# Weight units carried over by DMA transposes, and the first FFN tile placed inside the end of the attention phase

## The diff under test

Weight units no longer pass through TensorE: GpSimd and ScalarE split a unit into high and low parts as it lies, and one DMA transpose carries both parts into place in the next chunk. The rounds are 4, 5, 5, 5, 5, 5, 5 and 0 units, so that the last chunk has none. The magnitudes of the units go to PSUM banks 6 and 7 (0 and 1 in chunk 0) instead of a buffer in SBUF. The rows are normalised by ScalarE with a scale and a shift, where VectorE subtracted and multiplied. The chunks are written out instead of looped over. The two phases are one block: the first FFN tile is prepared in the last chunk, its gate and up products stand between the steps of the last chunk's normalising and out product, and the down weights are loaded during the last chunk. The FFN's banks for gate and up are (2, 3), (4, 5), (0, 1).

```diff
+    UNITS_OF = (4, 5, 5, 5, 5, 5, 5, 0)
...
+        parts = [bv_b[:].bitcast(f16), tiles.xhl[:].rearrange("p a d -> p (a d)"), parts2[:]]
...
-        raw = [sb(f"w_unit{n}", [P, 512], f32, ph) for n in range(4)]
-        wm = [sb(f"w_mag{n}", [P, 512], f32, ph) for n in range(2)]
...
+                def cross_unit(w):
+
+                    sp.wait_ge(s["w_lo"], w.u + 1)
+                    hl = parts[w.part][:, 0:2 * w.width]
+                    if w.down:
+                        dst = raw[w.slot][:].bitcast(f16)[:, 0:2 * w.width].rearrange("p (b n) -> p b n", n=P)
+                    else:
+                        c = w.tile * P + w.col * F
+                        dst = gate_up[:, :, :, c:c + P].rearrange("p h k n -> p (h k) n")
+                    sp.dma_start_transpose(dst, hl).then_inc(w_tr[w.part], 16)
+
+                def store_unit(w):
+                    sp.wait_ge(w_tr[w.part], 16 * crossings(w))
+                    hl = raw[w.slot][:].bitcast(f16)[:, 0:2 * w.width].rearrange("p (h k n) -> p h k n", h=2, n=P)
+                    for h in range(2):
+                        sp.dma_start(dn_rows[:, h, w.col * 4:w.col * 4 + w.width // P, w.tile * P:(w.tile + 1) * P],
+                                     hl[:, h, :, :]).then_inc(w_st[w.slot], 16)
+
+                def exchange(i):
+
+                    out_, in_ = units[i - 1] if i >= 1 else [], units[i]
+                    for n in range(len(out_) + 2):
+                        if n < len(out_):
+                            cross_unit(out_[n])
+                        if 1 <= n <= len(out_) and out_[n - 1].down:
+                            store_unit(out_[n - 1])
+                        if 2 <= n < len(in_) + 2:
+                            if n - 2 < len(out_) and out_[n - 2].down:
+                                sp.wait_ge(w_st[n - 2], 16 * stores(out_[n - 2]))
+                            load_unit(in_[n - 2])
+                    for w in in_[len(out_):]:
+                        load_unit(w)
...
+                    exchange(i)
+                    p = i % 2
+                    sp.wait_ge(s["nl_ok"], i + 1)
                     sp.dma_start(qs[p][3 * DK:3 * DK + 1, :, :], nh[:, :]).then_inc(s["nm_dma"], 16)
                     sp.dma_start(qs[p][3 * DK + 1:3 * DK + 2, :, :], nl[:, :]).then_inc(s["nm_dma"], 16)
                     if i < last:
-                        stack_q(*nxt(j, p))
+                        stack_q(i + 1)
+                    if i == last:
+                        sp.wait_ge(s["s_ps"], H * last)
+                        for w in every:
+                            if w.down:
+                                sp.wait_ge(w_st[w.slot], 16 * stores(w))
+                        rows.load_down(sp)
                     if i >= 1:
-                        store(*prev(j, p))
+                        store(i - 1)
                     if i == last:
-                        residual(j, p, False)
-                    if i >= 6:
-                        store_units(Round(j, p, i, i - 6))
-
-                def store(j, p):
-                    for t in range(TC):
-                        row = row_of(sp, j, p, t)
-                        sp.wait_ge(s["x1_ok"], count(j, p, TC, t + 1))
-                        sp.dma_start(x1_rows[bass.ds(row, P), :],
-                                     xr[:, t, :]).then_inc(s["x1_out"], 16)
-
+                        residual(i)
+                        tiles.transposed(sp, 0, 0, 0)
...
+                def unit_low(w):
+                    hl = parts[w.part]
+                    pool.wait_ge(s["w_hi"], w.u + 1)
+                    g.tensor_tensor(hl[:, w.width:2 * w.width], raw[w.slot][:, 0:w.width], hl[:, 0:w.width],
+                                    ALU.subtract).then_inc(s["w_lo"], 1)
...
+                    if i < last:
+                        pool.wait_ge(s["wn_ok"], i + 1)
+                        for w in here[0:3]:
+                            unit_scaled(w)
+                        if i + 2 <= last:
+                            norm_stats(i + 2)
+                        for w in here[3:]:
+                            unit_scaled(w)
+                        for w in here:
+                            unit_back(w)
+                    else:
+                        tiles.scaled(pool, 0, 0)
+                        tiles.rstd(pool, 0, 1)
+                        tiles.back(pool, 0, 0)
+                        tiles.low(pool, 0, 0, 0)
+                        residual(i)
...
-                        pe.wait_ge(s["of_ok"], count(j, p, HG, hg))
+                        pe.wait_ge(s["of_ok"], HG * i + hg)
+                    elif i == last:
+                        pe.wait_ge(tiles.s["xq_ok"], 1)
                     elif i >= 1:
-                        pe.wait_ge(s["on_ok"], count(*prev(j, p), HG, HG))
+                        pe.wait_ge(s["wq_q"], units[i][-1].u + 1)
...
-                def unit_transposed(rnd, n, where=None):
-
-                    u, slot, width = rnd.unit(n)
-                    if n >= 2 or rnd.index > last:
-                        if where is None:
-                            pe.wait_ge(s["wt_lo"], u - 1)
-                    pe.wait_ge(s["w_o"], u + 1)
-                    o = bank[slot if where is None else where]
-                    for k in range(width // P):
-                        m = nc.tensor.transpose(o[:, k * P:(k + 1) * P], raw[n][:, k * P:(k + 1) * P], ident[:])
-                    m.then_inc(s["wt_ps"], 1)
...
+                def attended(part):
+                    if part == 0:
+                        spread_sums(last, 0)
+                        spread_sums(last, 1)
+                    if part == 1:
+                        spread_sums(last, 2)
+                        spread_sums(last, 3)
+                    if part == 2:
+                        out_product(last, 0, TC)
+
                 pe.wait_ge(s["exp_ok"], H * NCH)
-                for hg in range(HG):
-                    spread_sums(NCH // 2 - 1, 1, hg)
-                out_product(NCH // 2 - 1, 1, last, 0, 1)
-                out_product(NCH // 2 - 1, 1, last, 1, 2)
-                for n in range(rnd.size):
-                    unit_transposed(rnd, n, 2 + n)
-                out_product(NCH // 2 - 1, 1, last, 2, TC)
+                for w in range(3):
+                    pe.wait_ge(w_tr[w], 16 * max(crossings(e) for e in every if e.part == w))
+                rows.tensor(pe, attended, s["x1_ok"], TC * NCH)
...
+                def normalise(i):
+                    act.wait_ge(s["shift_ok"], i + 1)
+                    for t in range(TC):
+                        a.activation(xc[:, t, :], xc[:, t, :], ACT.Identity, bias=shift[:, t:t + 1],
+                                     scale=rstd[:, t:t + 1]).then_inc(s["xn_ok"], 1)
...
+                def unit_magnitude(i, w):
+
+                    if w.slot >= 2:
+                        act.wait_ge(s["wq_q"], w.u - 1)
+                    elif i >= 1:
+                        act.wait_ge(s["on_ok"], HG * i)
+                    act.wait_ge(s["wq_a"], w.u + 1)
+                    b = bank[(6 if i >= 1 else 0) + w.slot % 2]
+                    a.activation(b[:, 0:w.width], raw[w.slot][:, 0:w.width], ACT.Abs, scale=GRID
+                                 ).then_inc(s["wq_m"], 1)
+
+                def unit_high(w):
+                    act.wait_ge(s["w_o"], w.u + 1)
+                    if crossings(w) >= 2:
+                        act.wait_ge(w_tr[w.part], 16 * (crossings(w) - 1))
+                    a.copy(parts[w.part][:, 0:w.width], raw[w.slot][:, 0:w.width]).then_inc(s["w_hi"], 1)
...
+                    if 1 <= i < last:
+                        for w in here[0:3]:
+                            unit_magnitude(i, w)
+                        if i + 2 <= last:
+                            normalise(i + 2)
+                        for w in here[3:]:
+                            unit_magnitude(i, w)
+                    elif i == last:
+                        act.wait_ge(s["on_ok"], HG * i)
+                        tiles.magnitude(act, 0, 0, 0, 6)
+                        tiles.centred(act, 0, 1, 1)
...
-                def normalise(j, p):
-                    dve.wait_ge(s["rstd_ok"], count(j, p, 1, 1))
-                    for t in range(TC):
-                        d.tensor_scalar(xc[:, t, :], xc[:, t, :], mean[:, t:t + 1], rstd[:, t:t + 1],
-                                        ALU.subtract, ALU.mult).then_inc(s["xn_ok"], 1)
...
-                def unit_low(rnd, n, where=None):
-                    u, slot, width = rnd.unit(n)
-                    o = bank[slot if where is None else where]
-                    if rnd.down:
-                        hl = raw[n][:].bitcast(f16)
-                        hi, lo = [hl[:, h * 512:h * 512 + width].rearrange("p (k n) -> p k n", n=P) for h in range(2)]
...
-                    dve.wait_ge(s["wt_hi"], u + 1)
```

(246 more changed lines are left out.)

1065 lines of the change are left out of this document (416 added, 649 removed).

## The program it belongs to

```python
def fp4_quant_dequant(x):
    shape = x.shape
    xb = x.reshape(shape[:-1] + (shape[-1] // BLOCK, BLOCK))
    scale = jnp.max(jnp.abs(xb), axis=-1, keepdims=True) / 6.0
    scale = jnp.maximum(scale, jnp.float32(1e-12))
    xn = xb / scale
    idx = jnp.searchsorted(_MID, jnp.abs(xn))
    q = _GRID[idx] * jnp.sign(xn) * scale
    return q.reshape(shape)
...
gate = fp4_linear(x, w_gate)
y = fp4_linear(x, w_up)
h = jax.nn.silu(gate) * y
return fp4_linear(h, w_down)
...
x = x + jnp.tanh(g_xattn[0]) * _L0_xattn_ref(_layernorm(x, axis=-1), ctx_512, ctx_512, ...)
x = x + jnp.tanh(g_ffn[0]) * _L0_ffn_ref(_layernorm(x, axis=-1), L0_ffn_w_gate, L0_ffn_w_up, L0_ffn_w_down)
```

## The kernel as it stood

| what | before |
|---|---|
| time, median of 3 runs | 1176.86 us (1175.13 to 1177.37) |
| the profiled execution | 1174.66 us, its span 1172.9 us |
| TensorE matmuls busy | 1067.8 us, 91% of the span |
| VectorE, ScalarE, GpSimd busy | 995.1, 445.4, 535.4 us |
| TensorE busy and granted clock, 300 to 360 us | 56.77 us, 1.00 |
| the same, 360 to 420 us | 43.14 us, 0.83 |
| the same, 420 to 450 us | 24.45 us, 0.90 |
| the same, 450 to 480 us | 22.14 us, 0.82 |
| the same, 480 to 500 us | 18.03 us, 1.00 |
| the same, 500 to 520 us | 19.90 us, 1.00 |
| rounding of a weight unit on VectorE, 180 to 400 us | 1004 ns and 712 ns |
| DMA transpose in the FFN, issue to landing | 2.7 and 2.8 us (medians) |
| one FFN tile on the chain | 14.26 us gate and up, 7.12 us down |

### One profiled run, no edit

One profiled execution on the slowest core, in us unless ns is written; L12 is line 12 of the kernel. 1 busy time (PEld: TensorE's weight loads), 2 busy tenths in 40 slices (PEclk: granted clock), 3 DMA queues, 4 the chain that ended last, 5 costly groups with the idle time before them and its releaser, 6 DMA issues.

```text
span 1172.9 us, 17474 instructions
## 1 busy us (share of the span) xinstructions
PE 1067.8 (91%) x5665; PEld 507.0 (43%) x5665; DVE 995.1 (85%) x2032; ACT 445.4 (38%) x738; POOL 535.4 (46%) x529
## 2 busy tenths in 40 slices
PE   5466999999999585899999999999999999999997
PEld 3141543544434231344444444444444444444443
DVE  4797989889889777689999899898998998988973
ACT  1324465555655343233333333333333333333331
POOL 5212645646455446154544444435445444354342
PEclk8877999999999788999999999999999999999999
DMA  5843254253252432533232332333233323322331
GB/s 206 260 172 92 97 176 127 75 188 102 107 152 56 141 109 77 191 86 88 80 81 81 94 87 73 82 87 87 70 85 94 81 76 85 87 79 76 78 91 48
DMA packets 192904, 123.20 MB, mean 105 GB/s; under 512 B 143961, under 2 KB 159073, under 8 KB 192609
## 3 DMA queue, kind: packets, MB, share of 16 engines
q1 hardware_dynamic: 192000, 121.67, 35.7%
q10 hardware_dynamic: 864, 1.05, 0.2%
HBM read 57.68 MB, written 19.66 MB: 66 GB/s over the span
## 4 chain that ended last, share of the span: by engine, by line
PE 68%; DVE 17%; issue 6%; POOL 3%; DMA 3%; ACT 2%; DVEq 0%; SPq 0%; ACTq 0%; POOLq 0%
PE bank L1486 36%; PE bank L1502 19%; DVE nm L932 5%; PE bank L567 3%; PE bank L642 2%; PE bank L646 2%; PE bank L620 2%; DVE st L894 1%; DVE w_unit L979 1%; PE bank L631 1%; PE bank L659 1%; DVE probs_out L937 1%; DVE am_gu L1000 1%; PE bank L544 1%; DVE xr L942 1%
## 5 line engine op out<-in xcount | busy, mean ns | idle before, releaser
L1486 PE MATMUL bank<-gate_up,qf 128*128 128x512 f16 (+1 forms) x2304 | 461.6, 361 | 3.6 <-DMA qf<-xhl 2.0
L1486 PEld LDWEIGHTS bank<-gate_up,qf 128*128 128x128 f16 x2304 | 225.2, 98 | 238.3 <-DMA qf<-xhl 2.4
L1502 PE MATMUL bank<-down_w,h_across 128*128 128x512 f16 x1056 | 234.8, 381 | 4.6 <-DMA h_across<-h_parts 4.5
L1438 POOL TENSOR_TENSOR h<-h,hsn 128x512 f32<-128x512 f32 (+1 forms) x96 | 93.2, 985 | 147.0 <-DVE hsn L1638 147.0
L1502 PEld LDWEIGHTS bank<-down_w,h_across 128*128 128x128 f16 x1056 | 103.5, 98 | 127.7 <-issue 7.3
L1542 ACT ACTIVATE bank<-h 128x512 f32<-128x512 f32 (+1 forms) x96 | 54.3, 566 | 235.6 <-DVE h L1612 235.6
L1446 POOL TENSOR_TENSOR h_parts<-h,h_parts 128x512 f16<-128x512 f32 (+1 forms) x96 | 101.8, 1074 | 0.0
L1533 ACT CAST h_parts<-h 128x512 f16<-128x512 f32 (+1 forms) x96 | 56.0, 583 | 102.5 <-POOL h L1438 102.5
L620 PE MATMUL bank<-woh,ohl 128*128 128x512 f16 x256 | 83.3, 392 | 11.1 <-DVE xr L942 8.3
L1593 DVE TENSOR_TENSOR h<-sg,bank 128x512 f32<-128x512 f32 (+1 forms) x96 | 61.1, 637 | 34.6 <-ACT sg L1525 34.5
L1276 POOL TENSOR_TENSOR xc<-xc,xs 128x512 f32<-128x512 f32 x32 | 34.3, 1072 | 107.6 <-DVE xc L1271 107.6
(11 more groups left out here) (172 smaller groups left out, 1684.0 us busy)
## 6 DMA issues: line engine op xcount, KB each, us to landing
xc<-in_x_dram SPq DMA_DIRECT2D x8, 1024.0 KB, 5.2
qs<-qh SPq DMA_DIRECT2D x64, 128.0 KB
xr<-in_x_dram SPq DMA_DIRECT2D x8, 1024.0 KB, 5.1
x_after_attention<-xr SPq DMA_DIRECT2D x32, 256.0 KB, 2.9
xc<-x_after_attention SPq DMA_DIRECT2D x32, 256.0 KB, 3.0
yr<-x_after_attention SPq DMA_DIRECT2D x32, 256.0 KB, 3.0
out_dram<-yr SPq DMA_DIRECT2D x32, 256.0 KB, 2.0
qs<-ql SPq DMA_DIRECT2D x32, 128.0 KB
```

The source lines that it names most:

```text
L1438: g.tensor_tensor(blocks(hb[p][:, a:b]), blocks(hb[p][:, a:b]), per_block(hsn[:, a // BLK:b // BLK], WIDE[c] // BLK), ALU.mult).then_inc(s ...
L1486: m = mm(bank[2 * c + half][:, 0:WIDE[c]], xt[:, a, :], w[:, kt, col:col + WIDE[c]], start=n == 0, stop=n == 3 * KT - 1)
L1502: m = mm(bank[7][:], across(ft, h), w[:, ft, :], start=ft == 0 and n == 0, stop=ft == FT - 1 and n == 2)
```

## A guess before measuring

It took attention to be bound by a chain alternating between VectorE and TensorE, the unchanged second phase by TensorE. Sum: 1176.9 - 12 (steady chunks) + 2 (chunk 0) - 30 (end of attention) = 1137 us, 8 times in 10 between 1112 and 1160.

## Timing with the edit

Run time stayed within half a per cent, down by 0.38%.

| | before | after |
|---|---|---|
| time, median (8 runs each) | 1175.89 us | 1172.42 us (1169.22 to 1173.43) |
| ratio, 95% interval | | 0.9962 [0.9953, 0.9971] |
| TensorE matmuls busy | 1067.8 us | 1059.8 us |
| VectorE busy | 995.1 us | 938.6 us |
| ScalarE, GpSimd busy | 445.4, 535.4 us | 465.3, 566.5 us |

VectorE lost 56 us of work and TensorE 8 us, and the kernel became 3.5 us faster. Every number is a difference of two starts; those of a steady chunk are means over chunks 1 to 5, which end with the `nl` of chunk 6.

A forecast was written before the change was run, and what follows sets the result against it.

The forecast's parts named there:

- Four transposes, 2.4 us of the chain, leave each of five steady chunks: 12 us.: Steady attention chunks: four TensorE transposes of weight units, 0.59 us each on the chain, go; 2.4 us a chunk, 12 us booked.
- VectorE is relieved of 5.2 us a chunk.: VectorE in a chunk: four subtractions and four normalising steps go, 5.2 us; waiting for the fifth unit's rounding eats much of it.
- Chunk 0 pays 2 us for two more units.: Chunk 0 of attention: four weight units instead of two, booked as plus 2 us.
- The end of attention gives 30 us: 24 of the 32 idle ones and 6 of transposes.: End of attention: weight rounds leave the last chunk, tile 0 fills gaps; 24 us TensorE idle and 6 us transposes saved.
- The crossings delay the row maxima on the queue: 1190 us: Shared DMA queue: five crossings push 13 us ahead of the maxima in six chunks; about 1190 us; slower overall given 0.07.

## Afterwards

### Why the prediction was wrong

The main cause: in the steady chunks (1 to 5) the work that was removed turned into waiting, and the fifth unit that was added came on top. The change took nine units out of the last chunk and the end of attention and put two into chunk 0, one into each steady chunk and two into chunk 6. With four units in every chunk instead, six of the 34 left out, the kernel took 1160.15 us instead of 1172.42 us, and 8.6 us of that came in the five steady chunks. The steady chunk was then 45.77 us, against 47.49 us with five units and 45.90 us before the change. In the five steady chunks of that four-unit kernel TensorE worked 8.5 us less than before the change and idled 7.9 us more. So most of what the end of attention won was paid for earlier.

- **"Four transposes, 2.4 us of the chain, leave each of five steady chunks: 12 us."** The step that failed. The five chunks became 8.0 us longer. The transposes were on the chain and did leave it: with as many units as before, the attend steps (TensorE's scores, weighted values and sums of each group of heads) fell from 10.98 to 9.48 us a chunk. But waits took their place, 0.7 us ahead of the attend steps and 0.7 us behind them, and the chunk kept 0.13 us of the booked 2.4. The prediction named the wait of the attend step for the fifth unit's rounding, and charged it only to VectorE's gain, not to TensorE's: the fifth unit adds a magnitude ahead of the exps and a rounding ahead of the attend step, and it cost 1.72 us a chunk, as much as its work on VectorE. With it the stretch from the row maxima to the first copy of the attend step grew from 13.73 to 16.25 us, and the one behind it fell by only 0.93 us. The diff also held two moves in VectorE's order that the prediction did not book. The first out-product step slid behind the row statistics; put back alone, it gave 4.7 us (1167.76 us). The scale steps of the next units slid ahead of the projection's input; what that cost was not tried apart.
- **"VectorE is relieved of 5.2 us a chunk."** True as work, and worth little as time: with as many units a chunk as before the change, the chunk was 0.13 us shorter than before. What VectorE no longer did, it spent waiting: over the whole run its idle time ahead of the attend copies rose from 28.8 to 60.0 us.
- **"Chunk 0 pays 2 us for two more units."** It paid 3.6 us, and 2.2 us more were lost ahead of its row maxima, where the traces of seven kernels with the change differ among themselves by up to 2.7 us; neither was tried apart.
- **"The end of attention gives 30 us: 24 of the 32 idle ones and 6 of transposes."** Right in kind, too large: 17.5 us. From chunk 6's row maxima to the first down product TensorE's busy time fell from 105.9 to 99.5 us, the booked 6 us, and its idle time from 32.0 to 20.9 us, 11.1 us where 24 were booked. The first FFN tile inside the end of attention was worth 9.4 us (with it behind, the kernel took 1181.77 us). But at its start TensorE idled 4.15 us for the transpose of the tile's rows, which took 7.92 us beside the load of the residual, and then ran at the lower level of its clock: the granted clock was 0.64 from 454 to 462 us, and 1.00 from 462 to 480 us. And the stretch from chunk 6's row maxima to chunk 7's, in which five units are prepared where it had been three, still took 47.2 us; with four units in chunk 6 it took 43.2 us.
- **"The crossings delay the row maxima on the queue: 1190 us"**, the way to the other side, did not happen. With each transpose replaced by a plain copy of the same bytes the kernel took 1171.76 us and its chunk the same 47.49 us. The last crossing of a steady chunk was issued at 234.8 us, the loads behind it by 239.0 us and the row maxima's parts at 241.4 us, so the queue was free. Nor does the 1190 us come out of its own terms: six times 13 us less 30 us is 48 us more, which is 1225 us.

Put together, +2.2 and +3.6 and +8.0 us against -6.2, -2.1 and -9.2 us give -3.7 us, where the sum had been +2, -12 and -30. Left open: what the fifth unit costs once the out-product step is back in its place, since the two were not undone together, and how the 1.4 us of new waits with four units divide between that step and the moved scale steps.

### What to carry to other kernels

Time that a piece of work takes on the chain is a bound on what its removal gives, not a forecast of it: here 2.4 us of transposes gave 0.13 us a chunk, as other waits closed the gap. In a chunk that alternates between two engines, read for each stretch what is waited for last, and check where the work that is moved in will stand in program order ahead of it. When small steps on an engine change places, ask who waits for the one that slid back: here 0.75 us of VectorE work, four microseconds late, cost 1 us in each of the five steady chunks. On a shared DMA queue, look at what is in flight when the urgent transfer is issued: the transpose of the first FFN tile's rows took 7.9 us issued just behind the residual's load and 2.8 us ahead of it, and the down weights, harmless to it when they were issued at 432.7 us, ran beside the stores when they were issued 14 us later, and the last store took 11.1 us.

### What the runs showed of the hardware

- A VectorE step with two inputs in SBUF slows down beside GpSimd, one with an input in PSUM does not. A rounding step of a unit took 670 to 681 ns with the magnitudes in PSUM, and means of 727 to 1232 ns by group with them in SBUF, single ones 0.68 to 1.43 us, while GpSimd scaled other units; the kernel before, with its magnitudes in SBUF, took 1004 ns and 712 ns. The 4-element sums of the row statistics, with both inputs in SBUF, took 1.0 to 1.1 us beside GpSimd's scaling and mostly 0.15 to 0.17 us otherwise. The page "SBUF — State Buffer" of the Trainium skill, section "Who interferes with whom", says that a VectorE instruction with two SBUF inputs contends with a GpSimd instruction that reads SBUF, and one with at most one, outside the 2-port modes, does not. These lines agree.
- DMA transfers from one queue slow each other: the transpose of a tile's rows landed in 2.8 us with nothing else under way at its issue, and in 7.92 us issued 0.5 us behind the 1024 KB load of the residual and with a read of 256 KB following. The stores landed in a median of 3.1 us over the run, and the last of them took 11.1 us beside the load of the down weights.
- TensorE's clock fell in the steady chunks when its waits grew: 1.00 granted before, 0.97 after, and the eight value products of one attend step took 1.93 us (granted clock 0.50) instead of 1.06 us (1.00). The same wait of 1.05 us did not always end in the lower level.
